# Four semaphores in turn for the scatters of finished tiles

## The diff under test

The scatters' one semaphore becomes a ring of four. Scatter `q` signals semaphore `q % 4` and waits for the scatter four tiles back. At the end GpSimd waits for all four.

```diff
+OUT_RING = 4
...
-        s_out = sem("out_stored")
+        s_out = sems("out_stored", OUT_RING)
...
             def scatter(q):
                 pool.wait_ge(s_acc, SUMS[last_item(EXTRAS + q)])
-                at_least(pool, s_out, 16 * q)
+                at_least(pool, s_out[q % OUT_RING], 16 * (q // OUT_RING))
                 n = TAIL if q == TILES - 1 else P
                 nc.gpsimd.indirect_dma_start(
                     out=out, out_offset=bass.IndirectOffsetOnAxis(ap=order[0:n, q:q + 1], axis=0),
                     in_=acc[0:n, q, :], in_offset=None,
-                ).then_inc(s_out, 16)
+                ).then_inc(s_out[q % OUT_RING], 16)
...
-            pool.wait_ge(s_out, 16 * TILES)
+            for n in range(OUT_RING):
+                pool.wait_ge(s_out[n], 16 * len(range(n, TILES, OUT_RING)))
```

## What the kernel has to compute

```python
x = x + gnn(layernorm(x), edge_index, weight, attn_l, attn_r)
tokens = layernorm(x)
probs = softmax(tokens @ router_w.T)
rw, re = top_k(probs, 2)
rw = rw / rw.sum(-1)
out = tokens
for e in range(8):
    h = gelu(tokens @ w1[e] + b1[e])
    out = out + combine[:, e] * (h @ w2[e] + b2[e])
return x + out
```

## The kernel as it stood

| | |
|---|---|
| time, median of 3 runs | 448.42 us (443.3 to 450.3) |
| the profiled execution | 448.5 us, span 446.8 us |
| TensorE (PE) busy | 361.9 us, 81% |
| VectorE (DVE) busy | 344.9 us, 77% |
| ScalarE (ACT) busy | 278.7 us, 62% |
| GpSimd (POOL) busy | 246.8 us, 55% |
| gathers of sorted rows, line 544 | 76, 986 ns each, 2.8 us from issue to landing |
| scatters, line 553 | 49, 1031 ns each, 2.5 us from issue to landing |

### Its profile

The page is one execution under the profiler, slowest core; times in us unless marked ns, Lnnn a source line. Parts: engine busy times, 40 slices in busy tenths (PEclk is TensorE's granted clock), DMA queues, the critical chain, the costliest instruction groups (busy, mean ns, idle before and its releaser), DMA issues.

```text
span 446.8 us, 11487 instructions
## 1 busy us (share of the span) xinstructions
PE 361.9 (81%) x3546; PEld 323.7 (72%) x3546; DVE 344.9 (77%) x1160; ACT 278.7 (62%) x715; POOL 246.8 (55%) x241
## 2 busy tenths in 40 slices
PE   5959979787999754455999999999998989887930
PEld 3758879676988644343999889999996877776830
DVE  4579499989899999793888788888886777776620
ACT  3474646455665645851767778888886767764710
POOL 8788887878787400005555545665555455554331
PEclk9997998999999985856999999999999999999885
DMA  5383745757576740332223222222212212221110
GB/s 155 99 223 84 203 140 165 204 180 219 168 226 194 227 109 5 91 82 67 81 75 88 75 64 85 76 85 74 88 61 87 75 61 75 74 79 58 61 36 22
DMA packets 30087, 48.25 MB, mean 108 GB/s; under 512 B 5720, under 2 KB 22898, under 8 KB 30028
## 3 DMA queue, kind: packets, MB, share of 16 engines
q0 software_dynamic: 10896, 29.61, 23.0%
q1 hardware_dynamic: 18378, 17.32, 13.3%
q10 hardware_dynamic: 756, 0.58, 0.4%
HBM read 34.42 MB, written 13.07 MB: 106 GB/s over the span
## 4 chain that ended last, share of the span: by engine, by line
PE 47%; DVE 18%; DMA 12%; POOL 9%; issue 7%; ACT 4%; DVEq 0%; ACTq 0%; POOLq 0%
PE bank L1476 14%; PE bank L1459 13%; POOL acc L507 7%; DMA work<-token_table,order 7%; DMA acc<-in_x_dram,index 4%; PE bank L1423 4%; PE bank L1318 4%; PE bank L1294 3%; PE bank L1470 2%; PE bank L1308 2%; DMA out_dram<-acc,order 2%; PE bank L1297 2%; PE bank L1285 2%; PE bank L1409 1%; DVE row_out L1020 1%
## 5 line engine op out<-in xcount | busy, mean ns | idle before, releaser
L507 POOL DMA_INDIRECT acc<-in_x_dram,index x98 | 115.6, 1180 | 29.3 <-issue 23.8
L544 POOL DMA_INDIRECT work<-token_table,order x76 | 74.9, 986 | 91.9 <-DVE order L1170 52.7
L1459 PE MATMUL bank<-work,w_hi 128*128 128x128 f16 x1000 | 99.1, 221 | 0.2 <-DVE work L1204 0.2
L725 ACT ACTIVATE h<-bank,b_col 128x128 f32<-128x128 f32 x250 | 77.4, 360 | 26.1 <-PE bank L1459 25.8
L1459 PE MATMUL bank<-work,w_lo 128*128 128x128 f16 x500 | 91.7, 221 | 0.0
L553 POOL DMA_INDIRECT out_dram<-acc,order x49 | 50.5, 1031 | 71.2 <-DVE acc L1238 32.3
L1459 PEld LDWEIGHTS bank<-work,w_hi 128*128 (+1 forms) x1000 | 83.0, 99 | 3.4 <-DVE work L1204 0.7
L1238 DVE SCALAR_TENSOR_TENSOR acc<-bank,work,acc 128x256 f32<-128x256 f32 (+1 forms) x125 | 60.4, 483 | 21.9 <-PE bank L1476 20.1
L1220 DVE SCALAR_TENSOR_TENSOR h_lo<-h,h_hi 128x256 f16<-128x256 f32 x125 | 52.5, 420 | 22.2 <-ACT h_hi L731 21.8
L1476 PE MATMUL bank<-w_hi,h_lo 128*128 (+1 forms) x250 | 68.9, 276 | 0.0
L1476 PE MATMUL bank<-w_lo,h_hi 128*128 (+1 forms) x250 | 68.8, 275 | 0.0
(11 more groups left out here) (210 smaller groups left out, 718.7 us busy)
## 6 DMA issues: line engine op xcount, KB each, us to landing
acc<-in_x_dram SPq DMA_DIRECT2D x42, 112.0 KB
work<-in_L_ffn_w_dram SPq DMA_DIRECT2D x16, 256.0 KB, 3.8
token_table<-row_out SPq DMA_DIRECT2D x28, 133.0 KB, 3.2
token_table<-row_out SPq DMA_DIRECT2D x3, 931.0 KB, 6.3
acc<-in_x_dram,index POOLq DMA_INDIRECT x98, 3.6
work<-token_table,order POOLq DMA_INDIRECT x76, 2.8
acc<-in_x_dram SPq DMA_DIRECT2D x1, 784.0 KB
out_dram<-acc,order POOLq DMA_INDIRECT x49, 2.5
```

The lines of the kernel that those rows point to most:

```text
L507: nc.gpsimd.indirect_dma_start(out=xds[:, t % RING, n, :], out_offset=None, in_=x, in_offset=bass.IndirectOffsetOnAxis(ap=index[:, n, t:t ...
L544: nc.gpsimd.indirect_dma_start(out=rows[:, k % ROWS_RING, :], out_offset=None, in_=table, in_offset=bass.IndirectOffsetOnAxis(ap=order[:, ...
L725: last = nc.scalar.activation(h32[:, i % RINGS, f * P:(f + 1) * P], bank[i % RINGS][:, f * P:(f + 1) * P], ACT.Gelu, bias=bias_of(f), scal ...
L1459: last = nc.tensor.matmul(bank[i % RINGS][:, f * P:(f + 1) * P], first_weights(i, lo, c, f), x2T[:, r, half, c * P:(c + 1) * P], start=(m ...
```

## Forecast, written ahead of the run

GpSimd's serial scatter chain, 3.23 us a tile against TensorE's 3.08, was taken to hold TensorE up. Up to 20 us of stalls and about 8 at the end make 28 at most; 24 kept gives 424 us, range 418 to 435.

## On the chip

The kernel now needs 5.7% less time.

With the change the kernel took 421.77 us, median of 10 runs (419.82 to 426.02), against 449.46 us before, median of 10 runs (443.3 to 453.4). The ratio is 0.943, 95% interval 0.938 to 0.948. The profiled execution has a span of 419.3 us, against 446.8.

A forecast was written before the change was run, and what follows sets the result against it.

The forecast's parts named there:

- The gap ahead of a scatter is a wait for the scatter before, though it is put down to VectorE.: GpSimd, expert stage: the 0.97 us ahead of the second scatter is a wait for the earlier scatter's landing, not VectorE.
- The prediction's 0.7 us: GpSimd's scatter chain: time added to the 2.40 us from issue to landing when a scatter waits for the one before.
- The chain takes 3.23 us a tile, slightly slower than TensorE.: Expert stage: scatters 3.23 us apart against TensorE's 3.08 us a tile use up eight gathered rows, then hold TensorE up.
- Up to 20 us of TensorE's stalls go.: TensorE from 330 us: 1040 matmuls took 100 us, 80 at its pace; up to 20 us of stalls go.
- About 8 us of scatters left over at the end.: After the last accumulation (429.4 us): about 8 us of scatters go, the last starting 0.7 us after its accumulation.
- I keep 24 of 28, for late gathers and a start-up that stays.: Whole gain: of 28 us at most, 24 are counted, allowing for some late gathers and a start-up that stays.
- The bound of 28: TensorE's stalls (up to 20 us) and leftover end scatters (about 8 us) together save 28 us at most.
- The other side: scatters in flight delay the gathers, 461 us.: Shared queue: scatters delay gathers, each tile half a microsecond longer over 26 tiles, some 461 us; chance of slower 0.02.
- The milder one: the gaps are real waits for accumulations, 440 us.: Gaps ahead of scatters really wait for accumulations, so only the end's 8 us go: about 440 us; no separate chance.

## Review

### Why the prediction was right

The prediction was 424 us, range 418 to 435, and faster by over 2% with a chance of 0.92; measured were 421.77 us, against 449.46 before, a ratio of 0.943 (0.938 to 0.948).

**The main cause.** Each scatter waited for the landing of the one ahead, and a gather stands behind each scatter in GpSimd's program. So GpSimd's round of scatter and gather took a landing plus 0.74 to 1.01 us, 3.65 us on average, while TensorE needs 3.09 us for a tile. The ring of eight tiles of gathered rows hid this until about 330 us, with TensorE at 520 matmuls in 40 us as after the change; then ScalarE waited for rows (25.8 us in all) and TensorE for ScalarE (10.4 us). Without the wait the round falls in with TensorE's 3.09 us. With the wait put back for the scatters between gathers alone the kernel took 440.36 us, with it put back for the last seven scatters alone 426.63, against 448.19 for the whole old kernel and 421.88 with no wait between scatters at all. So of some 26 us the stage with gathers is worth 18.5 to 21.6, by whether the end is already free, and the end the rest. No run moved the gathers ahead of the scatters, so it stays open whether that order alone would bring as much.

**"The gap ahead of a scatter is a wait for the scatter before, though it is put down to VectorE."** Right. In 47 of the 48 steps of the old kernel the step was the landing and 0.74 to 1.01 us more. The prediction's 0.7 us is a little short: its own 3.23 us less a landing of 2.40 leaves 0.83.

**"The chain takes 3.23 us a tile, slightly slower than TensorE."** Right in kind, too small in size: 3.23 us is the step at the shortest landing, 2.4 us. Landings up to 4.2 us, and one pause that no landing explains, made the mean 3.65. At 3.23 us the chain would lose about 6 us over the 41 steps, not 17.6. The prediction counted the loss from matmuls instead (1040 in 100 us), so that the sum did not suffer from it.

**"Up to 20 us of TensorE's stalls go."** Right as a bound: 17.6 us by the traces, from the first scatter to the last accumulation.

**"About 8 us of scatters left over at the end."** 8.7 us by the traces. The prediction let the last scatter start 0.7 us after its accumulation, which its rows don't show (the 0.69 us in them stand ahead of the accumulation); it started 0.3 us after. With the end free and the stage serial the gain was 7.8 us; with the end serial and the stage free, the end cost 4.9 us (426.63 against 421.77). The two parts overlap: with the stage free the scatter of tile 41, ahead of the seven, started 18.8 us before the last accumulation ended, in the old kernel 14.1 us before.

**"I keep 24 of 28, for late gathers and a start-up that stays."** This was the mis-sized term. 27.7 us came (449.46 less 421.77), of which about 1.1 us, by the spans, lie ahead of the stage, in code that the change doesn't touch; 26.4 us came from the stage and the end. After the change ScalarE waited for no gathered row in this stage, so nothing had to be kept back. The bound of 28 was nearer to this than 24.

**The other side: scatters in flight delay the gathers, 461 us.** It did not happen. Gathers landed in 3.0 us (median in this stage) before and after, and in 3.0 with no bound on the scatters in flight at all (421.88 us; the slowest took 5.0 us there, 4.3 before).

**The milder one: the gaps are real waits for accumulations, 440 us.** It did not hold: between gathers, too, the gaps were waits for landings. The kernel does take 440.36 us when only the last seven scatters are freed, but there the waits for landings between gathers had been put back.

### What to carry to other kernels

GpSimd waited here for its own store to land before it issued the next, and so paid the landing and 0.74 to 1.01 us in every round, 3.2 to 5.0 us, though its two instructions took 2.0; the loads that stand behind the stores in its program paid as well. In such a program, compare the round with the pace of the engine that should set it: here it was 3.65 against 3.09 us, while GpSimd was busy for only 55% of the span. Here a second store in flight was enough (421.58 us). Where an idle gap is put down to an engine or a transfer, look whether the gap and the landing move together, or whether the gap stays when the wait is left out, before believing it.

### What the hardware showed beside this

In all six profiles the step to the scatter of tile 39 is long with no wait that explains it: 5.63 us before, though the scatter ahead had landed after 2.4 us and the tile had been accumulated 11 us earlier, and 4.22 us after. It stands at the same place of the program in each; its cause stays open.

In the kernel before, TensorE's longest stall follows that pause. The gather behind the late scatter landed at 413.11 us, and TensorE had stood idle for 2.48 us when it went on at 413.78. From the chain that ended last, before (start, us, what):

```profile
409.19 3.92 DMA work<-token_table,order
...
415.62 1.28 PE bank L1459 x12
...
418.09 0.67 PE bank L1459 x12
```

Twelve matmuls of the same line took 1.28 us there and 0.67 later. TensorE's granted clock, 1.00 (2.4 GHz) from 262 to 414 us, was 0.50 (1.2 GHz) from 415 to 417. From 414 to 417 us it did 23 matmuls, where its full pace is 39 (520 in 40 us); an estimate from this is 1.2 us of the 17.6. With the wait put back between gathers alone, TensorE idled 2.67 us at the same place and its clock stayed at 1.00, so what made it fall is not shown.

Scatters of the same shape landed in 2.4 to 4.2 us before and in 2.4 to 4.6 after, ahead of the last one (5.8 us in both; it has 106 rows, the others 128). What makes some of them long was not tried. In a serial chain every such landing was paid in full; with two in flight no step shows one.
